# A new order of work in the front of an attention kernel: token transposes, norms, value blocks and the first exps

**Profiler page.** The page is one execution under the profiler, slowest core; times in us unless marked ns, Lnnn a source line. Parts: engine busy times, 40 slices in busy tenths (PEclk is TensorE's granted clock), DMA queues, the critical chain, the costliest instruction groups (busy, mean ns, idle before and its releaser), DMA issues.

```text
span 343.6 us, 4901 instructions; the slowest of 8 cores (341.5 to 343.6 us)
## 1 busy us (share of the span) xinstructions
PE 321.4 (94%) x1689; PEld 258.9 (75%) x1689; DVE 259.4 (75%) x508; ACT 222.7 (65%) x408; POOL 132.9 (39%) x128
## 2 busy tenths in 40 slices
PE   8599999999999899999999999979999999788993
PEld 7487778787878687888888888758888878555572
DVE  2587657777787668888888788899979797977452
ACT  1347436677785677876968778886666574453733
POOL 0560024334543455553645434466654442033000
PEclk9899999999999999999999999999999999999998
DMA  6930033003303033410420333356000000000005
GB/s 131 343 109 3 0 92 79 15 0 93 92 32 92 0 94 76 119 52 10 117 58 1 93 92 124 92 147 193 1 0 2 0 2 0 1 2 0 31 33 181
DMA packets 12312, 22.35 MB, mean 65 GB/s; under 512 B 1280, under 2 KB 3456, under 8 KB 12160
## 3 DMA queue, kind: packets, MB, share of 16 engines
q1 hardware_dynamic: 12288, 22.05, 23.8%
HBM read 9.46 MB, written 2.10 MB: 34 GB/s over the span
## 4 chain that ended last, share of the span: by engine, by line
PE 73%; DVE 13%; ACT 8%; DMA 3%; issue 2%; POOL 0%; SPq 0%; ACTq 0%
PE pT L555 14%; PE pJ L527 9%; PE pO L570 8%; PE pO L571 8%; PE pS L545 7%; PE pS L544 7%; PE pJ L602 5%; PE pv L725 3%; DMA raw_wv<-in_wv 3%; PE pq L527 2%; PE pv L527 2%; DVE PL L1016 1%; ACT OB L818 1%; DVE OT L999 1%; DVE OT L1000 1%
## 5 line engine op out<-in xcount | busy, mean ns | idle before, releaser
L448 POOL TENSOR_SCALAR PR<-PR,rinv 128x1024 f32<-128x1024 f32 x64 | 72.2, 1128 | 113.1 <-DVE rinv L990 112.9
L1016 DVE TENSOR_TENSOR PL<-pT,PH 128x512 fp32r<-128x512 f32 x128 | 82.1, 683 | 26.2 <-ACT PH L840 25.7
L840 ACT ACTIVATE PH<-pT 128x512 fp32r<-128x512 f32 x128 | 69.6, 596 | 43.5 <-PE pT L555 43.1
L986 DVE TENSOR_REDUCE nmax<-pS 128x1 f32<-128x1024 f32 x64 | 77.9, 1217 | 10.1 <-PE pS L545 9.7
L809 ACT ACTIVATE PR<-pS,nmax 128x1024 f32<-128x1024 f32 x64 | 71.6, 1119 | 2.2 <-DVE nmax L986 1.9
L555 PE MATMUL pT<-consts,PR 128*128 128x128 f32 x512 | 67.1, 274 | 4.4 <-DVE PL L1016 2.8
L555 PEld LDWEIGHTS pT<-consts,PR 128*128 128x128 f32 x512 | 58.9, 141 | 14.9 <-issue 4.7
L570 PE MATMUL pO<-PH,VS 128*128 128x512 f32 x128 | 51.8, 405 | 1.7 <-DVE PL L1016 1.7
L544 PE MATMUL pS<-KHL,QS 128*128 128x512 f32 x128 | 50.6, 395 | 0.0
L571 PE MATMUL pO<-PL,VS 128*128 128x512 f32 x128 | 50.4, 394 | 0.0
L545 PE MATMUL pS<-KHL,QS 128*128 128x512 f32 x128 | 50.4, 393 | 0.0
(11 more groups left out here) (189 smaller groups left out, 445.6 us busy)
## 6 DMA issues: line engine op xcount, KB each, us to landing
KHL<-HL SPq DMA_DIRECT2D x22, 256.0 KB, 3.6
QS<-HL SPq DMA_DIRECT2D x22, 128.0 KB, 2.8
X<-in_x_tokens SPq DMA_DIRECT2D x4, 512.0 KB, 11.1
raw_q<-in_wqk SPq DMA_DIRECT2D x8, 256.0 KB, 3.6
raw_wv<-in_wv SPq DMA_DIRECT2D x2, 512.0 KB, 10.5
KHL<-KHL SPq DMA_DIRECT2D x2, 512.0 KB, 4.3
raw_image<-in_wo SPq DMA_DIRECT2D x1, 1024.0 KB, 6.2
X<-in_x SPq DMA_DIRECT2D x2, 512.0 KB, 6.7
```

The source lines that it names most:

```text
L448: pool.tensor_scalar(PR[g % 2][:, :], PR[g % 2][:, :], M["rinv"][:, g:g + 1], 1.0, ALU.mult, ALU.mult)\
L840: act.activation(PH[ck % 2][:, 4 * half:4 * half + 4, (g % 4) * P:(g % 4 + 1) * P], pT[half][:, :].rearrange("p (k n) -> p k n", k=4), ACT ...
L986: dve.tensor_reduce(nmax[:, g:g + 1], pS[g % 2][:, :], AX.X, ALU.max, negate=True).then_inc(S["a_max"], 1)
L1016: dve.tensor_tensor(PL[ck % 2][:, ks, qs], pT[half][:, :].rearrange("p (k n) -> p k n", k=4), f32(PH[ck % 2][:, ks, qs]), ALU.subtract).th ...
```

**Starting point.**

- time, median of 3 runs: 354.08 us (345.54 to 356.52)
- profiled execution: its time / its span: 346.33 us / 343.6 us
- TensorE busy: 321.4 us (94% of the span)
- VectorE / ScalarE / GpSimd busy: 259.4 / 222.7 / 132.9 us
- TensorE busy, 0 to 18 us: 12.90 us, granted clock 0.91
- TensorE busy, 18 to 27 us: 8.19 us
- TensorE busy, 27 to 52 us: 23.98 us
- TensorE busy, 52 to 66 us: 13.15 us
- TensorE busy, 66 to 330 us: 254.96 us, granted clock 1.00
- chain that ended last: 73% TensorE, 13% VectorE, 8% ScalarE, 3% DMA

**Task.**

```python
n = (x - mean_c(x)) / sqrt(var_c(x) + 1e-6)             # norm over the 512 channels of a token
q, k, v = (n @ W.T + b for W, b in three projections)   # 8 heads of 64
attn = softmax(q @ k.T / 8) ; o = attn @ v ; x = x + (o @ Wo.T + bo)
t = x as tokens ; t = t + ffn(ln(t))                    # gate-like small network, two 3-layer pipelines
```

**Change tried.** Each engine's list for the front is written anew. TensorE drops the last four warm-up matmuls (Z4); value blocks 0 and 1 are each made in two parts (a: passes 0 to 7, b: passes 8 to 11) with the back transposes of blocks 2 and 3 between them, projection 0 stands behind back transposes 6 and 7. ScalarE computes the first root (M0) in front of the weight copies w2 and w3. VectorE makes two low parts of the value weights itself (s0, s1), and GpSimd the other two (w2, w3) and holds its other weight work until the third norm (g3). Projection 3 goes to bank pq1 instead of pv1. On ScalarE the exp of step 2 (in A1) stands in front of the copy of value block 7, and on VectorE its reciprocal (r2) with it. The contraction inside a value pass runs over 2, 3, 0, 1.

```diff
--- before.py
+++ after.py
@@ -217,12 +217,13 @@
 
 
 FRONT = {
-    "tensor": """Z9 T0 T1 Z12 T2 T3 Z4 B0 B1 T4 T5 V0 V1 B2 B3 T6 T7 V2 B4 B5 V3 Q0 B6 B7 V4 Q1 Q2 V5 Q3 P0 P1 V6 A0 V7 A1 A2""",
-    "scalar": """w2 w3 M0 N0 B0 B1 M1 V0 N1 M2 V1 B2 B3 N2 M3 V2 N3 B4 B5 V3 Q0 B6 B7 w5 V4 Q1 Q2 V5 Q3 P0 V6 A0
-        V7 A1 A2""",
-    "vector": """D0 T0 T1 N0 w0 w1 T2 T3 w4 B0 B1 N1 V0 T4 T5 N2 V1 B2 B3 T6 T7 N3 V2 B4 B5 V3 Q0 B6 B7 V4 w5 Q1 Q2
-        V5 P0 Q3 r0 P1 V6 A0 V7 A1 A2""",
-    "gpsimd": """w0 W0 v0 W1 v1 W2 v2 W3 v3 A0 A1 A2""",
+    "tensor": """Z9 T0 T1 Z12 T2 T3 B0 B1 a0 a1 T4 T5 B2 B3 b0 b1 T6 T7 V2 B4 B5 V3 B6 B7 Q0 V4 Q1 Q2 V5 Q3 P0 P1 V6
+        A0 t0 V7 A1 t1 A2 t2""",
+    "scalar": """M0 w2 w3 N0 B0 B1 M1 N1 B2 B3 M2 V0 V1 N2 M3 V2 B4 B5 N3 V3 B6 B7 w5 Q0 V4 Q1 Q2 V5 Q3 P0 V6
+        A0 t0 A1 V7 t1 A2 t2""",
+    "vector": """D0 w4 T0 T1 N0 T2 T3 w0 w1 B0 B1 N1 s0 s1 T4 T5 N2 V0 B2 B3 V1 T6 T7 N3 V2 B4 B5 V3 B6 B7 Q0 V4 w5 Q1 Q2
+        V5 P0 Q3 r0 P1 V6 A0 t0 r2 V7 A1 t1 A2 t2""",
+    "gpsimd": """g1 w2 w3 g3 W0 v0 W1 v1 W2 v2 W3 v3 A0 A1 A2""",
 }
 
 WITHIN = {
@@ -251,9 +252,7 @@
     def work(text):
         return [(k[0], int(k[1:])) for k in text.split()]
 
-    order = []
-    for kind, n in work(FRONT[engine]):
-        order += [(kind, n), ("t", n)] if kind == "A" and engine != "gpsimd" else [(kind, n)]
+    order = work(FRONT[engine])
     for g in range(3, STEPS):
         order += [("A", g)]
         if engine != "gpsimd":
@@ -420,10 +419,11 @@
     for kind, g in order:
         if kind == "w":
 
-            for n, k in enumerate((2, 3, 0, 1)):
-                pool.wait_ge(S["hi_v" if k >= 2 else "hi_v0"], n % 2 + 1)
-                pool.tensor_tensor(WV[:, 1, k, :], M["raw_wv"][:, k, :], f32(WV[:, 0, k, :]), ALU.subtract)\
-                    .then_inc(S["lo_v"], 1)
+            pool.wait_ge(S["hi_v"], g - 1)
+            pool.tensor_tensor(WV[:, 1, g, :], M["raw_wv"][:, g, :], f32(WV[:, 0, g, :]), ALU.subtract)\
+                .then_inc(S["lo_v"], 1)
+        elif kind == "g":
+            pool.wait_ge(S["f_var"], VAR_STEPS * g)
         elif kind == "W":
 
             raw = M["raw_q1" if g == 1 else "raw_q0"]
@@ -492,7 +492,7 @@
 
 def qk_bank(B, n):
 
-    return (B["pq0"], B["pq1"], B["pv1"], B["pv1"])[n]
+    return (B["pq0"], B["pq1"], B["pv1"], B["pq1"])[n]
 
 
 def row_bank(B, u):
@@ -704,27 +704,30 @@
             for t in range(CT):
                 mm = pe.transpose(pt[2 + n % 2][:, t * P:(t + 1) * P], XT[n][:, t * P:(t + 1) * P], ident)
             mm.then_inc(S["f_back"], 1)
-        elif kind == "V":
-
+        elif kind in "Vab":
+            first, last = {"V": (0, 12), "a": (0, 8), "b": (8, 12)}[kind]
             if n == 7:
-                pe.wait_ge(S["f_qk_lo"], 4)
+                pe.wait_ge(S["f_qk_lo"], 3)
             elif n >= 5:
                 pe.wait_ge(S["f_vlo"], n)
             elif n >= 2:
                 pe.wait_ge(S["f_vlo"], n - 1)
-            passes = [(z, w, k) for z, w in ((XH, 0), (XL, 0), (XH, 1)) for k in range(CT)]
-            for m, (z, w, k) in enumerate(passes):
+            passes = [(z, w, k) for z, w in ((XH, 0), (XL, 0), (XH, 1)) for k in (2, 3, 0, 1)]
+            for m in range(first, last):
+                z, w, k = passes[m]
                 if m == 0:
                     pe.wait_ge(S["hi_v"], 2)
+                    pe.wait_ge(S["f_hi"], n + 1)
+                elif m == 2:
                     pe.wait_ge(S["hi_v0"], 2)
-                    pe.wait_ge(S["f_hi"], n + 1)
                 elif m == CT:
                     pe.wait_ge(S["f_lo"], n + 1)
                 elif m == 2 * CT:
                     pe.wait_ge(S["lo_v"], CT)
                 mm = pe.matmul(value_bank(B, n)[:, :], z[:, k, n * P:(n + 1) * P], WV[:, w, k, :],
-                               start=(m == 0), stop=(m == len(passes) - 1))
-            mm.then_inc(S["f_v"], 1)
+                               start=(m == 0), stop=(m == 11))
+            if last == 12:
+                mm.then_inc(S["f_v"], 1)
         elif kind == "Q":
             h, chunk = divmod(n, NCH)
             if n < 2:
@@ -733,7 +736,7 @@
             elif n == 2:
                 pe.wait_ge(S["f_vlo"], 4)
             else:
-                pe.wait_ge(S["f_qk_lo"], 3)
+                pe.wait_ge(S["f_qk_lo"], 2)
             pe.wait_ge(S["w_lo"], h + 1)
             qk_passes(qk_bank(B, n), WQ[h], chunk, 0, 12).then_inc(S["f_qk"], 1)
         elif kind == "O":
@@ -1002,7 +1005,7 @@
     def attend(g):
         if g + 2 < STEPS:
             rowmax(g + 2)
-        if g + 1 < STEPS:
+        if g + 1 < STEPS and g != 1:
             recip(g + 1)
         if finished(g) is not None:
             head_output(finished(g))
@@ -1173,6 +1176,10 @@
         elif kind == "w" and n < CT:
             dve.wait_ge(S["wv_in1"], 16)
             dve.tensor_copy(M["WV"][:, 0, n, :], M["raw_wv"][:, n, :]).then_inc(S["hi_v0"], 1)
+        elif kind == "s":
+            dve.wait_ge(S["hi_v0"], n + 1)
+            dve.tensor_tensor(M["WV"][:, 1, n, :], M["raw_wv"][:, n, :], f32(M["WV"][:, 0, n, :]), ALU.subtract)\
+               .then_inc(S["lo_v"], 1)
         elif kind == "w" and n == 4:
             dve.wait_ge(S["consts_in"], 16)
             dve.tensor_scalar(b_qk[0:D, :], b_qk[0:D, :], QSCALE, None, ALU.mult).then_inc(S["bq"], 1)
```

**After the run.** Faster: a run takes 0.67% less time than it did.

| | before | after |
|---|---|---|
| time, median of 14 runs each | 350.0 us (345.09 to 358.03) | 347.61 us (342.29 to 352.64) |
| of these, runs without a late pair of cores (7 each) | 345.09 to 346.13 us, median 345.73 | 342.29 to 344.27 us, median 343.30 |
| ratio of those 7 runs | | 0.9933, 95% interval 0.9912 to 0.9954 |
| spans of the cores in the profiled run | 341.5 to 343.6 us | 336.8 to 340.9 us on cores 0 to 5 |

What follows compares the result with a forecast made beforehand. TensorE was taken to bound the kernel from the third block of values on, carrying earlier losses to the end. Start 1.8, waits 0.7 and ramp 1.0 us sum to 3.5 us off 346.3 us: 342.8 us, range 340.0 to 350.5 us.

Steps and rivals of the forecast that it cites:

- the sign: Whole kernel: forecast faster, 346.3 to 342.8 us, one per cent; chance of within 2% 0.87, faster by over 2% 0.10.
- three terms: Front and ramp of attention: 1.8 us at the start, 0.7 us of waits, 1.0 us in the ramp, together 3.5 us.
- the start: TensorE up to value block 2: back transposes from about 15.3 us, block 2 near 24.9 instead of 26.68 us, 1.8 us.
- the other side: Without the four warm-up matmuls TensorE may stay at low clock through two value blocks; kernel would end at 348.3 us.
- The price named for the other side: First two value blocks, if run at the low clock, would take 5.5 us more.
- Its reason: Without the four warm-up matmuls TensorE may stay at the low clock shown in the token transposes (1.97 against 1.09 us).
- The reason given for the start: First normalised tokens came only from 14.70 us on, because ScalarE had sat in a weight copy before the first root.
- The waits behind it: Projection 1 waited 0.77 us for the last low part of X; projection 0 behind back transposes saves 0.7 us.
- The 0.77 us in front of projection 1: Projection 1's wait for the last low part of X; 0.7 us of gain given for it.
- The ramp: Attention's ramp: with the exp of step 2 before the copy of value block 7, two waits go, 1.0 us.
- The 0.21 us in front of the scores of step 4: Ramp: scores of step 4 waited 0.21 us for the exp of step 2; this wait would go.
- The 0.85 us for the normalised probabilities: Ramp: transposes of step 2 waited 0.85 us for its normalised probabilities; this wait would go.

**Why the prediction had the sign right and the size too large.**

The sign was right, the size was not: 3.5 us (1.0%) were forecast; the changed kernel took 343.30 us in the median of its seven comparable runs against 345.73 us, 2.4 us less (0.67% by the ratio). Every one of the three terms missed on the slowest core, and the start missed most.

**The main cause of the gain** is that TensorE, whose queue sets the time from the first tokens on, reaches the third value block and the first scores sooner. On the slowest core of either profile the stretch from token transposes 2-3 to the first scores fell from 38.84 to 37.47 us, on a typical core (the median of all eight) from 39.07 to 36.06 us. Two parts of the change were undone to see what carries it. With the four warm-up matmuls put back between token transposes and back transposes, the back transposes started 0.9 us later at full clock and 1.7 us later at half clock, and the third value block 0.8 and 1.0 us later; the median core was 2.2 us ahead of the kernel before instead of 3.45 us (on another chip), and the time was 345.46 and 346.64 us where the kernel before took 346.56 us once. With the low parts of the value weights back on GpSimd and its other weight work no longer held, the third value block came 1.6 us later on cores at full clock, and their spans were 2.05 us under those of the kernel before instead of 3.45 us (eight cores only).

**The start, forecast 1.8 us, measured 0.93 us on the slowest core.** This is the step that failed most. The forecast laid out eight transposes at 1.1 us, two value blocks at 2.8 us each and 2.7 us for the rest behind a start at 15.3 us, all at full clock, and put half clock aside as the way in which the time could end on the other side. (Its own terms end at 24.7 us, so by them the gain would be 2.0 us and not 1.8.) The slowest core of the changed kernel did meet half clock. Where the tokens land late (12.72 us), TensorE has been idle for 4.26 us, the granted clock is 0.50 (1.2 GHz of 2.4), and it stayed there until 17.9 us: the back transposes took 1.92 us instead of 1.04 and the first pass of value block 0 took 1.89 instead of 1.17. Before, half clock ended at 16.2 us, with the token transposes and most of the four warm-up matmuls under it. With twelve more warm-up matmuls no core was at half clock once its tokens had landed, and from the token transposes to the third value block it took 10.51 instead of 12.48 us; so half clock over 5.2 us of work costs such a core 2.0 us. On another core of the changed kernel it lay over 3.8 us of work, and the stretch took 11.66 us. The price named for the other side, 5.5 us, was too high: the clock rose after 5.2 us of work, not after two whole blocks. Its reason was only half right: with the four warm-up matmuls put back, half clock lasted 6.8 us again on two cores, so leaving them out is not what lengthens it; it puts useful work under it. "TensorE: Matmul & The Clock Gate" in the Trainium skill says, in "Part 1: The HAM clock gate", that an idle array is gated to 1.2 GHz and that activity frees it to 2.4 GHz. The granted clock of 0.50 and 1.00 around that idle time agrees.

**The reason given for the start was partly another.** The forecast said that ScalarE had sat in a weight copy in front of the first root. The copies took 1.15 us; ScalarE had stood 9.04 us in front of them until the weights landed, and the root could only follow. It left out VectorE. In the kernel before, five operations of the norm on two columns took 0.4 to 1.2 us each on every core where the same ones take 0.16 us otherwise, because they met a GpSimd operation and ended with it; with the low parts back on GpSimd this returned (1.05 and 1.16 us) and TensorE waited 1.54 us for the normalised tokens 2. On cores at full clock that was some 1.6 us up to the third value block (median 12.8 against 11.2 us from the token transposes on) and 1.2 us at the first scores; on those at half clock it was 13.26 us up to the third value block, against 12.48 and 11.66 us. "SBUF — State Buffer" in the Trainium skill, "SBUF: two separate sides", says that VectorE and GpSimd share one pair of ports as an exclusive lock: between a GpSimd operation and a VectorE operation with two SBUF inputs, or in a mode that uses both ports, the later one is blocked for a whole instruction. The ends of the operations, which fall together within 0.04 us, agree.

**The waits behind it, forecast 0.7 us, measured 0.44 us on the slowest core.** The 0.77 us in front of projection 1 and a later 0.25 us went. That alone is worth more than was forecast: where nothing waited behind the third value block (three cores of the run with the low parts back on GpSimd), it took 23.9 us to the first scores instead of 25.4. But two new waits stand in their place. The one for the normalised tokens 6 shows as 0.34 us of idle time and moves the starts behind it by 0.8 us, on every core of the changed kernel; in its chain stands an operation of the fourth norm that took 1.11 us instead of 0.17, because it met the weight work that GpSimd had been made to hold until the third norm. With that hold undone, together with the place of the low parts, the operation took 0.17 us and the wait was gone. The other is for the on-chip copy of K in front of the first scores. That copy took 4.3 us on all eight cores before and 5.3 us or more on eight of 16 cores of the changed kernel, where it cost 0.3 us up to the first scores on the slowest core and 0.9 us on another. Why it takes longer there stays open; no run took its wait away alone.

**The ramp, forecast 1.0 us, measured 0.38 us on the slowest core and 0.5 us where the copy of K was in time.** The 0.21 us in front of the scores of step 4 went as forecast: from the transposes before them to these scores it took 1.01 us and takes 0.79 us. The 0.85 us for the normalised probabilities was the term that was mis-sized. It went, but the transposes of step 2 then waited 0.52 us for the low part of step 1, which VectorE makes behind a row maximum, so that from the scores of step 4 to these transposes it takes 1.68 instead of 2.05 us. With the exp and its reciprocal put back, both waits were back (1.01 and 2.05 us) and from the first scores to projection 2 it took 13.98 to 14.16 us against 13.46 to 13.64 us.

**Why a median core gained more than the time shows.** The time is that of the slowest of eight. With the cores left out that end some 10 us late, those of the changed kernel had a median 3.45 us under those of the kernel before on one chip. That this is close to the sum that was forecast is luck: in the profiles the median core gained 2.35 us up to the third value block, where 1.8 us were forecast, and 0.5 us in the ramp, where 1.0 us were. In four of the seven comparable runs of the changed kernel the slowest core was one with a mean clock of 0.987 or 0.988, and all such cores (9 of 94) have a median of 340.8 us, against 338.5 us for the others. The forecast was drawn from the slowest core of a profile but costed with the clock of the others.

**What stays open.** How much a kernel without half clock on any core would take. Twelve more warm-up matmuls got the clock but held the tokens back to 14.4 to 14.9 us on four cores (343.35 and 343.58 us); five matmuls tied to a landing got full clock in the token transposes of the late cores, but a core that started early idled for 1.13 us in value block 0 and fell to half clock there. The place of the first root, the order inside the value blocks, the hold on GpSimd and projection 3's bank were not tried alone.

**What to carry to other kernels.**

Where a kernel starts on data from DMA and its time is that of the slowest of many cores, cost the start on the core where the data land last, with the clock that it has there: matmuls that look like waste under half clock are cheap, and the useful ones that take their place run at half speed. Measure a wait from start to start: the idle time that a row shows can be less than half of what it moves (0.34 and 0.8 us here). Before a wait is counted as gain, look which wait stands next behind it. Short VectorE operations in a chain of dependences should not run beside long GpSimd ones, and work held back from one norm must not be let go onto the next.

**What the runs showed of the hardware.**

- Half clock lasted 3.4 us on core 4 of the kernel before (12.8 to 16.2 us) and 6.8 us on core 5 of the changed one (11.1 to 17.9 us), though in both TensorE was busy from the landing of the tokens on (13.27 and 12.72 us).
- The same DMA of tokens 2-3 let TensorE start between 9.2 and 13.3 us, over the cores and kernels whose queue in front was not lengthened past that; this spread of 4 us is larger than the whole change.
- The on-chip copy of K (512 KB) took 4.3 us from issue to landing on all eight cores of the kernel before and of the one with twelve more warm-up matmuls, and 4.3 to 5.9 us on those of the other kernels; from about 5.3 us on the first scores waited for it.
- An operation of VectorE on 128x2 elements took 0.16 us alone and up to 1.19 us when it met a GpSimd operation on 128x512.
- A wait of 0.21 us that the profile shows at a weight load alone was paid by the matmuls behind it: they started 0.22 us later.
